# Centring with two operations on GpSimd, earlier loads of the next image, and query matmuls between the last context and the output

**Trace summary.** How to read it: one execution, slowest core, us unless ns; L and a number is a source line. 1 busy time by engine, 2 the same in 40 slices (tenths; PEclk the granted TensorE clock), 3 DMA queues, 4 the chain that set the end, 5 groups by cost and what they waited for, 6 DMA issues and landing times.

```text
span 1995.2 us, 30987 instructions
## 1 busy us (share of the span) xinstructions
PE 1905.1 (95%) x9656; PEld 1613.9 (81%) x9656; DVE 1206.4 (60%) x2300; ACT 891.2 (45%) x1319; POOL 955.9 (48%) x510
## 2 busy tenths in 40 slices
PE   2889999999999999999989989999999999999998
PEld 1678778888888888888867878888888888888886
DVE  7976766565656565555679566655454555555552
ACT  2653344434443444444457433444444344444443
POOL 2447534434444444444464673444445453444344
PEclk9999999999999999999989999999999999999999
DMA  6122144554554545555582221454545444444543
GB/s 240 43 85 63 58 101 118 134 130 131 128 135 107 142 101 142 120 141 128 130 271 104 64 72 47 106 119 120 127 113 129 110 121 100 121 109 120 120 119 101
DMA packets 223148, 232.76 MB, mean 117 GB/s; under 512 B 21504, under 2 KB 189696, under 8 KB 223104
## 3 DMA queue, kind: packets, MB, share of 16 engines
q1 hardware_dynamic: 223104, 232.23, 43.9%
HBM read 72.76 MB, written 25.17 MB: 49 GB/s over the span
## 4 chain that ended last, share of the span: by engine, by line
PE 81%; DVE 7%; DMA 3%; POOL 3%; issue 3%; SPq 2%; ACT 1%; POOLq 0%; DVEq 0%; ACTq 0%
PE ps L844 46%; PE ps L913 22%; PE ps L917 12%; POOL x_blk L297 2%; DMA x_img<-in_x_dram 1%; DVE e_img L1153 1%; DVE x_lo L1063 1%; DMA x_blk<-in_x_dram 1%; POOL h_lo L275 1%; DVE x_lo_odd L1063 1%; SPq L395 1%; SPq L456 1%; PE ps L927 1%; DVE x_lo L1071 1%; DVE max_part L1322 1%
## 5 line engine op out<-in xcount | busy, mean ns | idle before, releaser
L314 POOL TENSOR_TENSOR pt_lo<-pt_raw,pt_hi 128x1024 fp32r<-128x1024 f32 x256 | 619.8, 2437 | 781.6 <-ACT pt_hi L688 780.1
L1188 DVE TENSOR_SCALAR_CACHE_REDUCE probs<-ps 128x512 f32<-128x512 f32 x512 | 351.0, 690 | 511.3 <-PE ps L844 502.2
L913 PE MATMUL ps<-v_hl,pt_hi 128*128 128x512 f32 x2048 | 520.2, 396 | 1.0 <-ACT pt_hi L688 1.0
L913 PEld LDWEIGHTS ps<-v_hl,pt_hi 128*128 128x128 f32 x2048 | 369.7, 189 | 68.9 <-ACT pt_hi L688 1.6
L688 ACT CAST pt_hi<-pt_raw 128x1024 fp32r<-128x1024 f32 x256 | 267.4, 1045 | 324.9 <-DMA pt_raw<-probs 308.0
L844 PE MATMUL ps<-k_hi,q_hi 128*128 128x512 f32 x1024 | 399.3, 390 | 0.4 <-DVE probs L1188 0.4
L844 PE MATMUL ps<-k_lo,q_hi 128*128 128x512 f32 x1024 | 399.0, 390 | 0.0
L844 PE MATMUL ps<-k_hi,q_lo 128*128 128x512 f32 x1024 | 398.7, 389 | 0.0
L1201 DVE STREAM_TRANSPOSE probs<-probs 128x1024 f32<-128x1024 f32 x248 | 309.0, 1246 | 112.3 <-ACT probs L680 99.3
L680 ACT ACTIVATE probs<-probs,neg_max 128x1024 f32<-128x1024 f32 x256 | 292.3, 1144 | 40.6 <-DVE neg_max L1213 40.6
L917 PEld LDWEIGHTS ps<-v_hl,pt_lo 128*128 128x128 f32 x2048 | 279.8, 191 | 23.2 <-POOL pt_lo L314 3.0
(11 more groups left out here) (143 smaller groups left out, 2210.2 us busy)
## 6 DMA issues: line engine op xcount, KB each, us to landing
pt_raw<-probs SPq DMA_DIRECT2D x1000, 128.0 KB, 2.7
x_res<-in_x_dram SPq DMA_DIRECT2D x96, 256.0 KB, 3.3
x_img<-in_x_dram SPq DMA_DIRECT2D x16, 1024.0 KB, 12.2
out_dram<-y_out SPq DMA_DIRECT2D x60, 256.0 KB, 2.6
x_blk<-in_x_dram SPq DMA_DIRECT2D x28, 512.0 KB, 3.8
q_scratch<-lin SPq DMA_DIRECT2D x32, 256.0 KB, 2.1
q_raw<-q_scratch SPq DMA_DIRECT2D x64, 128.0 KB, 2.4
pt_raw<-turned_first SPq DMA_DIRECT2D x24, 128.0 KB, 2.7
```

The lines of the kernel that those rows point to most:

```text
L314: nc.gpsimd.tensor_tensor(pt_lo[:, at].rearrange("p m (a j) -> p m a j", a=NQ), pt_raw[:, c].rearrange("p a m j -> p m a j"), pt_hi[:, at] ...
L913: nc.tensor.matmul(bank, pt_hi[:, at, k], v_hl[:, m], start=(m == 0), stop=False)
L1188: nc.vector.tensor_scalar(score_cols(j), ps[:, S_BANK + j % RING_S], SCALE, None, ALU.mult, ALU.max, accum_out=blk_max[:, j:j + 1]).then_i ...
```

**Timings so far.**

| | before |
|---|---|
| median of 3 runs | 1998.15 us (1990.86 to 2001.99) |
| the profiled execution: its time / its span | 1996.98 us / 1995.2 us |
| TensorE busy | 1905.1 us (95%) |
| VectorE busy | 1206.4 us (60%) |
| ScalarE busy | 891.2 us (45%) |
| GpSimd busy | 955.9 us (48%) |
| mean granted TensorE clock | 0.992 |

**Task.**

```python
xn = gn(x)                                     # 32 groups of 16 channels
g_vec = mean(softmax(xn, axis=2) * xn, axis=2) # per channel
kv_in = concatenate([broadcast(g_vec), xn], axis=1)
q = proj(proj(xn, q_w1, q_g1, q_b1), q_w2, q_g2, q_b2)   # proj: relu((w @ x) * g + b)
k = proj(proj(kv_in, k_w1, k_g1, k_b1), k_w2, k_g2, k_b2)
v = proj(kv_in, v_w, v_g, v_b)
attn = softmax(einsum('bcn,bcm->bnm', q, k) * 256 ** -0.5, axis=-1)
ctx = einsum('bnm,bcm->bcn', attn, v)
out = x + proj(ctx, o_w, o_g, o_b)
```

**Modification.** GpSimd's two centring instructions get a second operation, a multiplication by a [128, 1] tile that holds 1.0. The loads of the next image's blocks 0 to 3 are issued one by one as the score groups of the last tile end, ahead of that tile's turning transfers; blocks 4 to 7 and the weights follow earlier as well. VectorE, ScalarE and TensorE do the statistics, the split weights and the first block's parts earlier in `last_step`, and TensorE does the two halves of the first query product before and after the turning of the last context.

```diff
--- before.py
+++ after.py
@@ -84,6 +84,7 @@
         x_max = sb("x_max", [P, NC])
         rstd = sb("rstd", [P, NC])
         neg_mean = sb("neg_mean", [P, NC])
+        unit = sb("unit", [P, 1])
         e_bias = sb("e_bias", [P, NPAIR, NC])
         pair_max = sb("pair_max", [P, NPAIR, NC])
         pair_scale = sb("pair_scale", [P, NPAIR, NC])
@@ -123,7 +124,8 @@
             x_hi_odd = sb("x_hi_odd", [P, NC, BLK], F32R, region)
             x_lo_odd = sb("x_lo_odd", [P, NC, BLK], F32R, region)
 
-        WEIGHTS_END = (NW + 2 * NWQ) * TC // (2 * TC)
+        RAW_CHUNKS = -(-NW * TC // (2 * TC * KT))
+        SPLIT_CHUNKS = -(-(NW + 2 * NWQ) * TC // (2 * TC * KT))
         k_hi = sb("k_hi", [P, NO, HW], F32R)
         k_lo = sb("k_lo", [P, NO, HW], F32R)
         v_hl = sb("v_hl", [P, NT, 2 * TC], F32R)
@@ -294,8 +296,8 @@
                 pool.sem_inc(pool_ready, 1)
                 cols = slice(h * HALF, (h + 1) * HALF)
                 for c in range(NC):
-                    last = nc.gpsimd.tensor_scalar(x_blk[:, c, cols], x_blk[:, c, cols], neg_mean[:, c:c + 1], None,
-                                                   ALU.add)
+                    last = nc.gpsimd.tensor_scalar(x_blk[:, c, cols], x_blk[:, c, cols], neg_mean[:, c:c + 1],
+                                                   unit[:], ALU.add, ALU.mult)
                 last.then_inc(xkv_centred, 1)
 
             def x_high_rest(b, n, block, hi):
@@ -303,8 +305,8 @@
                 pool.wait_ge(q1_ready, START + results(b, n, 0) - NO)
                 pool.sem_inc(pool_ready, 1)
                 for c in range(NC // 2, NC):
-                    last = nc.gpsimd.tensor_scalar(hi[:, c], x_img[:, c, key_cols(block)], neg_mean[:, c:c + 1], None,
-                                                   ALU.add)
+                    last = nc.gpsimd.tensor_scalar(hi[:, c], x_img[:, c, key_cols(block)], neg_mean[:, c:c + 1], unit[:],
+                                                   ALU.add, ALU.mult)
                 last.then_inc(xh_half, 1)
 
             def pt_low(t, chunks, first=False, last=False):
@@ -345,12 +347,12 @@
                     for c in range(NCH):
                         pool.wait_ge(pt_in[c], START + (b + 1) * (NT * 16 * NQ))
                     x_high_rest(b + 1, 0, 0, x_hi)
+                    pool.wait_ge(img_ready, b * NBLK + NBLK + 2)
+                    pool.wait_ge(pv_done, START + (b + 1) * (NT * NCH))
+                    x_high_rest(b + 1, 1, 1, x_hi_odd)
                     q_weights_low(b + 1)
                 for co in range(NC):
                     add_residual(b * NBLK + NBLK - 1, co, True)
-                    if more_images and co == 1:
-                        pool.wait_ge(img_ready, b * NBLK + NBLK + 2)
-                        x_high_rest(b + 1, 1, 1, x_hi_odd)
 
             def image(b, more_images):
 
@@ -402,16 +404,13 @@
 
             def load_q_weights(b):
 
-                sp.wait_ge(pv_done, START + b * (NT * NCH) - (NCH - -(-WEIGHTS_END // KT)))
+                sp.wait_ge(pv_done, START + b * (NT * NCH) - (NCH - RAW_CHUNKS))
                 load_weights(slice(0, NWQ), wq_in)
-                load_block(b, 2)
-                load_block(b, 3)
+                for n in range(NBLK // 2, NBLK):
+                    load_block(b, n)
 
             def load_rest(b):
-                sp.wait_ge(pv_done, START + b * (NT * NCH))
                 load_weights(slice(NWQ, NW), wkv_in)
-                for n in range(4, NBLK):
-                    load_block(b, n)
                 sp.dma_start(wg_raw[:], w_glob.rearrange("(r p) o -> p r o", p=P)).then_inc(wg_in, 16)
 
             def arrived(b, blocks):
@@ -493,15 +492,15 @@
                         sp.sem_inc(res_free, 1)
                     load_res(b, blk, 0)
                     load_res(b, blk, 1)
+                if last and more_images and i == TPB - 2:
+                    for n in range(NBLK // 2):
+                        sp.wait_ge(scores_ready, START + (b + 1) * (NT * NJ) - NJ + n + 1)
+                        load_block(b + 1, n)
                 if not last:
                     turn_tile(t0 + i + 1, lambda: load_q(b, blk * TPB + i + 3, (i + 1) % 2), lambda co: None,
                               edge=first)
                 elif i < TPB - 1:
                     turn_tile(t0 + i + 1, lambda: None, lambda co: None)
-                if last and more_images and i == TPB - 2:
-                    sp.wait_ge(scores_copied, START + (b + 1) * (NT * NJ))
-                    load_block(b + 1, 0)
-                    load_block(b + 1, 1)
 
             def step_project(b, blk):
 
@@ -513,14 +512,13 @@
                 for i in range(1, TPB):
                     step(b, blk, i, more_images, True)
                 if more_images:
+                    arrived(b + 1, range(0, 2))
                     load_q_weights(b + 1)
-                    arrived(b + 1, range(0, 2))
+                    arrived(b + 1, range(2, 4))
                 for co in range(NC):
                     store_out(b, blk, co, True)
                     if more_images and co == 1:
-                        arrived(b + 1, range(2, 4))
-                if more_images:
-                    load_rest(b + 1)
+                        load_rest(b + 1)
 
             def image(b, more_images):
 
@@ -571,6 +569,7 @@
         def _(act):
             def q2_weights_high(b):
                 act.wait_ge(wq_in, b * 16 + 16)
+                act.wait_ge(pv_done, START + b * (NT * NCH) - (NCH - SPLIT_CHUNKS))
                 nc.scalar.copy(wq_hi[:, WQ2:], w_raw[:, WQ2:NWQ]).then_inc(wq2_hi_done, 1)
 
             def q1_weights_high(b):
@@ -760,21 +759,22 @@
                 pt_high(t, 3, True)
                 ct_high(t - 1, g * NC, TPB - 2)
                 if more_images:
-                    deviation(b + 1)
+                    nc.scalar.activation(small[:, 5, 0:1], ident[:, 0:1], ACT.Sqrt)
                     act.wait_ge(img_ready, b * NBLK + NBLK + 1)
                     act.wait_ge(mean_known, b + 2)
                     act.wait_ge(pt_in[2], START + (b + 1) * (NT * 16 * NQ))
                     x_high_block(b + 1, 0, 0, x_hi)
+                    deviation(b + 1)
+                    q2_weights_high(b + 1)
+                    q1_weights_high(b + 1)
                 ctx_part_out(t, 1)
                 ct_high(t, g * NC, TPB - 1)
                 if more_images:
-                    q2_weights_high(b + 1)
-                    q1_weights_high(b + 1)
+                    act.wait_ge(img_ready, b * NBLK + NBLK + 2)
+                    act.wait_ge(pv_done, START + (b + 1) * (NT * NCH))
+                    x_high_block(b + 1, 1, 1, x_hi_odd)
                 for co in range(NC):
                     project_out(g, co, True)
-                    if more_images and co == 1:
-                        act.wait_ge(img_ready, b * NBLK + NBLK + 2)
-                        x_high_block(b + 1, 1, 1, x_hi_odd)
 
             def image(b, more_images):
 
@@ -852,9 +852,9 @@
                               (w_hi[:, row + c, cols], lo[:, c])]
                 three(ps[:, bank], terms, done)
 
-            def q1(b, n, hi, lo):
+            def q1(b, n, hi, lo, parts=range(NO)):
                 pe.wait_ge(xl_ready, START + q_half(b, n, 1) + 1)
-                for oc in range(NO):
+                for oc in parts:
                     pe.wait_ge(q1_out, START + results(b, n, oc) + 1 - NO)
                     linear(oc, wq_hi, wq_lo, WQ1, NC, oc, hi, lo, q1_ready)
 
@@ -971,13 +971,18 @@
                 t = g * TPB + TPB - 1
                 for c in range(NCH):
                     context(t, 1, c, last=True)
+                    if more_images and c == 0:
+                        group_means(b + 1)
                     if c == 0:
                         turn_context(t - 1, g * NC, TPB - 2)
                     if more_images and c == 1:
-                        group_means(b + 1)
-                    if more_images and c == 2:
                         group_variances(b + 1)
+                if more_images:
+                    pe.wait_ge(wq_split, (b + 2) * NC)
+                    q1(b + 1, 0, x_hi, x_lo, range(0, 1))
                 turn_context(t, g * NC, TPB - 1)
+                if more_images:
+                    q1(b + 1, 0, x_hi, x_lo, range(1, NO))
                 for co in range(NC):
                     project_out(g, co)
 
@@ -995,8 +1000,6 @@
 
             def image(b, more_images):
 
-                pe.wait_ge(wq_split, (b + 1) * NC)
-                q1(b, 0, x_hi, x_lo)
                 q1(b, 1, x_hi_odd, x_lo_odd)
                 pe.wait_ge(wq2_split, b + 1)
                 q2(b, 0)
@@ -1046,6 +1049,8 @@
             pe.wait_ge(const_in, 64)
             group_means(0)
             group_variances(0)
+            pe.wait_ge(wq_split, NC)
+            q1(0, 0, x_hi, x_lo)
             with pe.Fori(0, BATCH - 1) as b:
                 image(b, True)
```

(11 more changed lines are left out.)

**Forecast.** The prediction took TensorE to bound both places where the change acts, with gaps. It summed 1998 - 4 (boundary) - 10 (key and value blocks) = 1984 us, with a range of 1971 to 2000 us.

**Outcome.**

| | before | after |
|---|---|---|
| median | 1996.82 us (4 runs, 1990.86 to 2001.99) | 1971.10 us (4 runs, 1970.71 to 1973.60) |
| profiled execution: its time / its span | 1996.98 / 1995.2 us | 1970.71 / 1968.9 us |
| TensorE busy | 1905.1 us | 1897.0 us |
| VectorE busy | 1206.4 us | 1187.4 us |
| GpSimd busy | 955.9 us | 896.4 us |

The change takes 25.7 us off. Both traces can be cut at the same instructions: the first matmul of the query product of the image's second block (the one that reads `x_hi_odd`; called the second query product here), VectorE's first write of `k_bias` (keys and values begin), the first score matmul (for the first image the second one, 0.2 us behind it, in every kernel), and, for the first image, the turning of the context of the tile two before its last.

What follows compares the result with a forecast made beforehand.

Steps and rivals of the forecast that it cites:

- the centring holds TensorE up through the low parts: Key and value blocks: TensorE waits 10 times, 13.3 us in all, for GpSimd's low parts, which follow its eight centrings.
- the instruction might take about half: GpSimd's centring in the key and value blocks: the two-operation form, its price open, takes about half the time.
- a block's path on GpSimd then shortens by 4 us: Key and value blocks: if the two-operation centring takes about half, each block's GpSimd path shortens by 4 us.
- this is worth 9 us, with a little clock on top, 10 in all: Key and value blocks: of TensorE's 13.3 us of waits, 9 us go, with a little clock regained; 10 us in the sum.
- the boundary nets 4 us: Image boundary: 5 us of wait and slow matmuls go, some waiting for the first query half returns; net 4 us less.
- the moved loads collide with nothing: Loads of blocks 0 to 3 move to a stretch with DMA share 0.00, so should collide with nothing.
- The strongest way to the other side: Second operation costs GpSimd a third more per element, 2.7 us in each of 14 blocks: 2013 us; chance of slower 0.12.

**Why the prediction was right in its direction and wrong in its size.**

**The cause of the measured gain.** It is the second operation on GpSimd's centring. With that alone the kernel took 1969.85 us against 1998.93 us, a ratio of 0.985 (0.9832 to 0.9868); with the rest of the change alone it took 1996.11 us, a ratio of 0.9992 (0.9977 to 1.0007). GpSimd does eight centrings of 128x256 and then two low parts per key block, and TensorE needs the low parts. The centring went from a median of 924 ns to 558 ns, the low parts came in time, TensorE's waits for them (13.3 us in the kernel before) went, and the two stages of keys and values went from 119.3 and 119.9 us to 108.2 and 108.1 us.

**That the centring holds TensorE up through the low parts: right.** With those moved to VectorE and the centring as slow as ever, the two stages took 108.8 and 108.0 us and the kernel 1975.99 us (one run). With the fast centring they take 108 us too, and in all of these TensorE is busy for 107 of them: below that it is TensorE's own matmuls that bound them.

**That the instruction might take about half, and that a block's path on GpSimd then shortens by 4 us: near, in part by luck.** The median of the instruction fell to 0.60 of what it was. In the block that was read, the eight centrings shortened by 2.3 us (8.22 to 5.95 us). Another 1.1 us came from the two low parts behind them (3.69 to 2.55 us), which the prediction did not count: before, they ran beside VectorE's low part of x, and both were stretched (VectorE's to 2.32 us, where it took 1.21 us in the changed kernel); now they are done ahead of it.

**That this is worth 9 us, with a little clock on top, 10 in all: the step that failed.** The term was mis-sized; it measured 22.9 us. Three things were missed. The prediction counted the 13.3 us of waits for GpSimd's low parts and took 9 of them; all of them went. TensorE's waits for VectorE's low parts of x fell by 3.2 us (5.1 us in 7 waits before, 1.9 us in 2 after). And TensorE's busy time for the same matmuls fell by 6.3 us, where about 1 us was put for the clock. About 3 us of that is the clock (an estimate): once in each stage, behind a wait, eight matmuls started 0.43 us apart in place of 0.23 us, in a window with a mean granted clock of 0.82, and now none do. Most of the rest is the overlap of neighbouring matmuls, 0.16 us, that each wait cost (an estimate of 2.4 us for 15 waits fewer). The idle time of the two stages, 18.5 us, could have been read from two windows; it fell by 16.6 us.

**That the boundary nets 4 us: wrong for the kernel, and in its own stretch right by luck.** The stretch from the turned context near the end of the first image to the first matmul of the next image's second query product shortened by 4.7 us, but not as the prediction had it. It expected 5 us from a wait of 3.37 us before the small matmul of the group means and the slow eight matmuls behind it. That wait went, but one of 2.60 us came before the small matmul of the group variances, and the eight matmuls behind it took 3.25 us against 2.00 us: 3.9 of the 5 us were back. It expected TensorE to reach the end of the contexts some 6 us sooner and to wait 4 to 6 us there for the first query half's parts; in the changed kernel's first trace TensorE got there 1 us sooner, 28.6 us behind the turned context in place of 29.6, and did not wait for them. (In the trace with two residual additions moved it did, for 5.86 us, and that boundary took 45.6 us.) The 4.7 us are 1.9 us less idle time and 2.8 us less busy time of TensorE, whose mean granted clock in the stretch went from 0.89 to 0.96.

The query stage behind it grew from 75.2 to 77.9 us, and in the kernel with the boundary part alone from 75.2 to 79.3 us, so that with this part alone the two together went only from 121.4 to 120.9 us. With the centring alone the two together take 118.7 us; with both parts 119.5 and, in another trace, 118.5 us. The boundary part thus adds nothing that can be told from zero. The prediction's sum for it stopped at the point where TensorE starts the second query product. In the stage behind, VectorE first waits 5.0 us for ScalarE's results of the first product, which come behind the four output blocks, and then its own instructions stretch beside GpSimd's. Which of these takes how much back is open. Taking one wait of VectorE away, by moving two residual additions, left the stage at 76.3 us against 76.5 us.

**That the moved loads collide with nothing: only nearly right for TensorE.** The first turned piece of the last tile took 4.7 us to land, where it took 2.7 us before. TensorE felt 0.3 us of it, as a wait for GpSimd's low part behind that piece. GpSimd's last two residual additions now wait 2.8 and 0.6 us for their rows, which they did not before, and VectorE waits 1.3 us for GpSimd's half of a block behind them; that the moved loads made these rows late is not shown.

**The strongest way to the other side, a second operation that costs a third more per element: it went the other way.** The price per element fell from 2.53 to 0.86 ns.

**What to carry to other kernels.**

Where an engine off the critical path does two jobs in order, and the critical engine needs the second, the first job's duration counts: read it from the waits for the second job, then add the waits for other engines' work that meets the late second job, and the slow matmuls behind some of the waits. Size such a term from the idle time of the whole stage (its length less the busy time of the bounding engine, in one window), and expect the gain to reach beyond it, since the busy time falls with the waits: 22.9 us came here from 18.5 us of idle time. And a gain read at a boundary has to be followed into the next stage, or it may be given back there: with the boundary part alone 4.1 of 4.6 us were.

**What the runs showed of the hardware.**

An instruction of GpSimd with two operations was faster than the same with one: 128x256 in 551 ns (multiplication by a tile of ones) or 472 ns (by an immediate), against 916 ns, all minima. From the sizes 256 and 512 the price is 0.86 ns per element with either second operand, against 2.53 ns with the addition alone. The Trainium skill, GPSIMD Engine Reference, section 3.1, gives 1.03 cycles per element for at most two operations; at the 1.2 GHz of its section 1 this is an estimate of 0.86 ns. The two-operation form agrees with it (0.86 ns), the one-operation form does not (2.53 ns), and there the measurement decides. These are the best cases: in the query stages, where GpSimd centres pieces of 128x512, the median fell only from 1897 to 1706 ns.

VectorE and GpSimd stretched each other where both made low parts at the same time, from two inputs in SBUF each. In the kernel before, GpSimd began its two at 1155.70 us and VectorE its `x_lo` of 128x1024 at 1155.95 us; the two took 3.69 us (2.55 us in the changed kernel) and VectorE's 2.32 us, and the next such instruction of VectorE was stretched too:

```profile
1158.18 1.75 DVE L1128 SCALAR_TENSOR_TENSOR v_hl<-v_tmp,v_hl 128x512 f32 x1
```

Where they did not meet, `x_lo` took 1.21 us in the changed kernel and at most 1.23 us with GpSimd's low parts on VectorE, there with the centring as slow as before. So it was the late low parts, and not the slow centring itself, that stretched `x_lo`. The Trainium skill, SBUF — State Buffer, section "Who interferes with whom", says that a VectorE instruction with two SBUF inputs contends with a GpSimd instruction that reads SBUF, and that the order of issue decides which of them is blocked; the trace agrees with it here, as `x_lo` was issued second and took 1.1 us longer. Beside the centring, which reads SBUF too, the trace does not show it: a low part of the keys that VectorE made at 1148.49 us, in the middle of the slow centring, took its usual 0.69 us.
